# States 1 to 19 of images 1 to 3: the middle tile's running sum as an accumulating DMA

**Profile.** The page is one execution under the profiler, slowest core; times in us unless marked ns, Lnnn a source line. Parts: engine busy times, 40 slices in busy tenths (PEclk is TensorE's granted clock), DMA queues, the critical chain, the costliest instruction groups (busy, mean ns, idle before and its releaser), DMA issues.

```text
span 4384.7 us, 26784 instructions
## 1 busy us (share of the span) xinstructions
PE 3491.1 (80%) x9118; PEld 1639.4 (37%) x9228; DVE 3284.9 (75%) x2095; ACT 1996.2 (46%) x2071; POOL 3077.2 (70%) x1422
## 2 busy tenths in 40 slices
PE   5655666477898989476898998486998986989999
PEld 2222222145443433155343333254343432644443
DVE  5999899889788988889788889898898885110000
ACT  2433334344565656344656555444656554111111
POOL 3888788789788988798888888798899885000000
PEclk8777777678899999688999999687999998989999
DMA  2111111111232223111232232111232221012222
GB/s 82 51 47 44 48 43 60 48 34 56 78 103 96 99 96 104 54 39 56 92 101 94 96 111 81 55 40 72 96 104 90 98 96 61 22 43 72 79 72 72
DMA packets 79408, 316.22 MB, mean 72 GB/s; under 512 B 9244, under 2 KB 16284, under 8 KB 79272
## 3 DMA queue, kind: packets, MB, share of 16 engines
q1 hardware_dynamic: 79272, 314.51, 21.2%
HBM read 306.55 MB, written 7.93 MB: 72 GB/s over the span
## 4 chain that ended last, share of the span: by engine, by line
PE 32%; DVE 28%; ACT 16%; POOL 12%; issue 11%; another core or an unknown queue 0%; DMA 0%; SPq 0%; POOLq 0%; DVEq 0%; ACTq 0%
DVE h L964 17%; PE ps L1464 11%; PE ps L1482 9%; POOL h L503 6%; POOL acc L519 6%; ACT ps L626 6%; DVE dbu L949 5%; ACT L626 3%; PE ps L1198 3%; ACT hid L753 2%; PE ps L1327 2%; ACT L753 2%; PE ps L1380 1%; PE ps L1359 1%; DVE dtu L940 1%
## 5 line engine op out<-in xcount | busy, mean ns | idle before, releaser
L503 POOL TENSOR_TENSOR h<-h,cbc 128x1024 f32<-128x1024 f32 (+1 forms) x768 | 1572.8, 2052 | 519.3 <-DVE h L964 517.4
L964 DVE TENSOR_TENSOR_SCAN h<-ps,dbu 128x1024 f32<-128x1024 f32 x768 | 1756.1, 2287 | 185.7 <-ACT ps L626 155.9
L519 POOL TENSOR_TENSOR acc<-acc,h 128x1024 f32<-128x1024 f32 x620 | 1472.3, 2388 | 78.1 <-ACT acc L565 27.8
L626 ACT ACTIVATE ps<-dt,ch 128x1024 f32<-128x1024 f32 x768 | 858.7, 1118 | 1451.6 <-DVE h L964 1448.9
L1482 PE MATMUL ps<-hid,ring 128*128 128x512 f32 x2304 | 1081.6, 612 | 18.0 <-DVE tmp L929 9.4
L1464 PE MATMUL ps<-xln,ring 128*128 128x512 f32 x2304 | 1055.1, 603 | 27.6 <-ACT dt L616 24.1
L949 DVE TENSOR_TENSOR dbu<-dtu,ps 128x1536 f32<-128x1536 f32 (+2 forms) x576 | 897.9, 1559 | 157.5 <-PE ps L1293 127.5
L1464 PEld LDWEIGHTS ps<-xln,ring 128*128 128x128 f32 x2304 | 445.6, 194 | 568.5 <-issue 526.4
L1482 PEld LDWEIGHTS ps<-hid,ring 128*128 128x128 f32 x2304 | 447.8, 196 | 541.9 <-issue 512.1
L753 ACT ACTIVATE hid<-ps,b_sb 128x512 f32<-128x512 f32 x384 | 256.4, 686 | 454.0 <-PE ps L1464 452.3
L1293 PE MATMUL ps<-bcs,sel 128*128 128x512 bf16 (+2 forms) x503 | 196.1, 390 | 305.5 <-DVE dbu L949 222.4
(11 more groups left out here) (127 smaller groups left out, 2183.8 us busy)
## 6 DMA issues: line engine op xcount, KB each, us to landing
ring<-in_wpk SPq DMA_DIRECT2D x192, 768.0 KB, 4.2
cbc<-c_rows SPq DMA_DIRECT2D x256, 512.0 KB, 3.7
spare<-in_x SPq DMA_DIRECT2D x7, 1536.0 KB, 7.9
out<-x SPq DMA_DIRECT2D x4, 1536.0 KB, 6.2
ring<-qk_rows SPq DMA_DIRECT2D x4, 576.0 KB, 5.9
ring<-in_wqkv SPq DMA_DIRECT2D x4, 576.0 KB, 7.0
tmp<-in_gmat SPq DMA_DIRECT2D x4, 448.0 KB, 3.5
u<-in_x SPq DMA_DIRECT2D x1, 1536.0 KB, 8.0
```

The source lines that it names most:

```text
L503: pool.tensor_tensor(h[:, j, first:], h[:, j, first:], cbc[:, n % 2, first:], ALU.mult).then_inc(hc_done, 1)
L519: pool.tensor_tensor(acc[:, j, :], so_far[:, j, :], h[:, j, :], ALU.add).then_inc(acc_done, count)
L626: act.activation(banks(DA, 2), dt[:, k % 2, j, :], ACT.Exp, scale=nega[:, j, n + k * N:n + k * N + 1]).then_inc(da_done, 1)
L964: dve.tensor_tensor_scan(rev(h[:, j, :], k), rev(banks(DA, 2), k), rev(dbu[:, n % 2, j, :], k), 0.0, ALU.mult, ALU.add).then_inc(scan_done, 1)
```

**Timings so far.**

- time, median of 3 runs: 4386.78 us (4385.1 to 4387.33)
- the profiled execution: 4386.51 us, span 4384.7 us
- PE, DVE, ACT, POOL busy: 80%, 75%, 46%, 70% of the span
- mean granted TensorE clock: 0.884 of full speed
- L503 POOL product: x768, 1572.8 us, mean 2052 ns
- L519 POOL sum: x620, 1472.3 us, mean 2388 ns
- L964 DVE scan: x768, 1756.1 us, mean 2287 ns
- load of 512 KB by SyncE (`cbc<-c_rows`), issue to landing: 3.7 us
- chain of waits, by line: DVE h L964 17%, POOL h L503 6%, POOL acc L519 6%

**Computes.**

```
# u: 384 channels x 1024 positions of one image; A, dt, B, C of direction k
for k in range(4):
    for n in range(16):
        h[t] = h[t-1] * exp(dt[t] * A[n]) + dt[t] * u[t] * B[n, t]   # scan over the positions
        y   += h * C[n]                                             # product, then sum
out = layernorm(y) ...
```

**Modification.** In images 1 to 3, for 0 < k * 16 + n < 20, the middle tile's sum `acc[:, 1] += h[:, 1]` is a DMA from SBUF to SBUF with an addition, issued by GpSimd behind that tile's product, ahead of the first tile's sum. The DMA has a semaphore of its own, and each reader of `acc` or writer of `h` waits for the count that belongs to it. All other sums stay additions on GpSimd.

```diff
+        acc_dma = [sem(f"acc_by_dma_{j}") for j in range(CT)]
+        SUM_DMA = (1,)
...
+        def by_dma(b, k, n, j):
+            return b >= 1 and j in SUM_DMA and 0 < k * N + n < SIDE
...
+        def previous(b, k, n):
+            if n:
+                return b, k, n - 1
+            return (b, k - 1, N - 1) if k else (b - 1, K - 1, N - 1)
...
                 pool.wait_ge(hc_done, (kk * N + n) * CT + (j + 1))
+                if by_dma(b, k, n, j):
+                    done, count = sums[previous(b, k, n) + (j,)]
+                    pool.wait_ge(done, count)
+                    pool.dma_start(acc[:, j, :], h[:, j, :], accum_op=ALU.add).then_inc(acc_dma[j], 16)
+                    return
...
                         product(b, k, n, 0)
                         product(b, k, n, 1)
-                        total(b, k, n, 0, 1)
-                        total(b, k, n, 1, 1)
+                        if by_dma(b, k, n, 1):
+                            total(b, k, n, 1)
+                            total(b, k, n, 0)
+                        else:
+                            total(b, k, n, 0)
+                            total(b, k, n, 1)
                         product(b, k, n, 2)
-                        total(b, k, n, 2, 1)
+                        total(b, k, n, 2)
...
                 if is_int(b, 0) and j < SUM_PE:
                     dve.wait_ge(acc_pe, (k * N + n) * SUM_PE + (j + 1))
-                else:
-                    dve.wait_ge(acc_done, t + 1)
+                elif (b, k, n) != (0, 0, 0):
+                    done, count = sums[previous(b, k, n) + (CT - 1 if is_int(b, 1) and k == 0 and n == 0 else j,)]
+                    dve.wait_ge(done, count)
```

More of the change, by code:

```diff
@@ L310, in build, with count_sums @@
         LATER_USES = len(first_uses) - K * USES
+        def by_dma(b, k, n, j):
+            return b >= 1 and j in SUM_DMA and 0 < k * N + n < SIDE
+        def count_sums():
+            counts, by_pool, by_queue = {}, 0, [0] * CT
+            for b in range(NB):
+                for k in range(K):
+                    for n in range(N):
+                        for j in range(CT):
+                            if b == 0 and j < SUM_PE:
+                                continue
+                            if by_dma(b, k, n, j):
+                                by_queue[j] += 16
+                                counts[b, k, n, j] = acc_dma[j], by_queue[j]
+                            else:
+                                by_pool += 1
+                                counts[b, k, n, j] = acc_done, by_pool
+            return counts
+        def previous(b, k, n):
+            if n:
+                return b, k, n - 1
+            return (b, k - 1, N - 1) if k else (b - 1, K - 1, N - 1)
+        sums = count_sums()
         def pieces(m, part):
@@ L423, in image_loads @@
                 if k == GN_K and n == SUM_N - 2:
-                    sp.wait_ge(acc_done, (b * K + k) * (N * CT) + 3 * CT)
+                    sp.wait_ge(acc_done, sums[b, k, 1, CT - 1][1])
                     group_blocks()
@@ L503, in product, with total @@
                 pool.tensor_tensor(h[:, j, first:], h[:, j, first:], cbc[:, n % 2, first:], ALU.mult).then_inc(hc_done, 1)
-            def total(b, k, n, j, count):
+            def total(b, k, n, j):
                 kk = b * K + k
@@ L512, in total @@
                 pool.wait_ge(hc_done, (kk * N + n) * CT + (j + 1))
+                if by_dma(b, k, n, j):
+                    done, count = sums[previous(b, k, n) + (j,)]
+                    pool.wait_ge(done, count)
+                    pool.dma_start(acc[:, j, :], h[:, j, :], accum_op=ALU.add).then_inc(acc_dma[j], 16)
+                    return
                 if k == TURN and n == 0:
+                    if j in SUM_DMA and b:
+                        done, count = sums[b, k - 1, N - 1, j]
+                        pool.wait_ge(done, count)
                     pool.tensor_tensor(tmp[:, j, :].rearrange("p (w h) -> p w h", h=HH), turned_rows(acc[:, j, :]),
-                                       h[:, j, :].rearrange("p (w h) -> p w h", h=HH), ALU.add).then_inc(acc_done, count)
+                                       h[:, j, :].rearrange("p (w h) -> p w h", h=HH), ALU.add).then_inc(acc_done, 1)
                     return
                 so_far = tmp if k == TURN and n == 1 else acc
-                pool.tensor_tensor(acc[:, j, :], so_far[:, j, :], h[:, j, :], ALU.add).then_inc(acc_done, count)
+                pool.tensor_tensor(acc[:, j, :], so_far[:, j, :], h[:, j, :], ALU.add).then_inc(acc_done, 1)
             for k in range(K):
@@ L527, in _ @@
                         pool.wait_ge(acc_out, 2 * SUM_PE)
-                    total(0, k, n, SUM_PE, CT)
+                    total(0, k, n, SUM_PE)
             def image(b):
@@ L858, in _ @@
             dve.sem_inc(scan_done, CT)
-            dve.sem_inc(acc_done, CT)
             dve.sem_inc(acc_pe, SUM_PE)
@@ L1439, in side @@
                     if m == 0:
-                        pe.wait_ge(acc_done, b * (K * N * CT) + (K * N * CT + CT))
+                        for j in range(SUM_PE if b == 0 else 0, CT):
+                            done, count = sums[b, K - 1, N - 1, j]
+                            pe.wait_ge(done, count)
                         pe.wait_ge(y_read, b * E_B + 1)
```

**Estimate beforehand.** VectorE was taken to set the pace where the change acts; less stretching of its operations and fewer late sums would save 4 to 5 us an image, 12 to 15 in three, giving 4374 us, 8 times in 10 between 4350 and 4408.

**Outcome.** New time over old: 1.0037, so close to no change.

| | before | after |
|---|---|---|
| time, median | 4386.78 us (4385.1 to 4390.61) | 4403.41 us (4401.1 to 4405.12) |
| ratio to before | | 1.0037 (95%: 1.0025 to 1.0048) |
| profiled execution | 4384.7 us span | 4401.5 us span |

The change made the kernel 16.6 us slower (0.37%).

A forecast was written before the change was run, and what follows sets the result against it.

The forecast's parts named there:

- VectorE sets the pace in states 1 to 19: Image 1, 290 us: VectorE busy 258.66 us, GpSimd 251.17; scans waited only 0.4 us for GpSimd's sums.
- the 76 to 80% forecast: GpSimd's busy share in states 1 to 19 of image 1, predicted to fall from 87% to about this.
- The issue of the DMA costs GpSimd 1 to 1.5 us: On GpSimd, each DMA issue, estimated at 1 to 1.5 us, replaces an addition of 2.39 us a state.
- The DMA lands in 6 to 8 us: Middle tile's sum: landing estimated at 6 to 8 us, with 9.0 us from product's end to next scan.
- The strongest way to a slower kernel: DMA takes 10 to 11 us; some 40 tight states wait 1 to 2 us: about 4430 us; slower by over 0.2%: 0.26.
- VectorE operations whose operands all lie in SBUF last 18 to 20 us longer in each image: In each 290 us, all-SBUF VectorE operations stretch beside busy GpSimd; perhaps a fifth of 18 to 20 us comes back.
- the 12 to 15 us forecast: Gain over three images, 4 to 5 us each, from less VectorE stretching and the few late sums.

**Why the prediction was wrong.**

The forecast was 4374 us, 13 us faster; the kernel took 4403.41 us, 16.6 us more. The main cause: the scaled identity of the softmax, a short VectorE operation, waits for the end of the GpSimd instruction that it meets. The change moved GpSimd's order so that it met the start of one instead of its middle, and its mean went from 1263 to 2521 ns.

- *VectorE sets the pace in states 1 to 19, the stages that were changed, and its scans hardly wait for GpSimd, so relief of GpSimd shortens nothing by itself.* This held. GpSimd's busy time in the 290 us of image 1 fell from 251.17 to 221.19 us. It is 76% of the stretch, at the lower end of the 76 to 80% forecast, and VectorE was still busy for 260.84 us of it. The scans' wait for GpSimd's sums even rose, from 0.4 to 1.3 us; the first tile's sum now stands behind the issue of the DMA.
- *The issue of the DMA costs GpSimd 1 to 1.5 us.* A little less, 0.9 us: 0.3 us of waiting for the product, then 0.6 us to the next addition's start in the timeline.
- *The DMA lands in 6 to 8 us and so just fits into the 9.0 us until the middle tile's next scan.* Mis-sized on the safe side: it landed in 4.5 us. With an eighth of the bytes it landed in 2.4 us and the kernel took 4402.85 us, the same. The Trainium skill, page "DMA: Bandwidth & Descriptors", section "Anatomy of one DMA — SWDGE (gpsimd) path", gives about 2.0 us plus the bytes at 436 GB/s for a DMA issued from GpSimd; an estimate by that page is 3.2 us for 512 KB and 2.15 us for 64 KB, so the small one, at 2.4 us, nearly agrees, and the large one, which also adds, is 1.3 us above it.
- *The strongest way to a slower kernel is a DMA of 10 to 11 us, for which the scans wait.* It was not that way that came true: it landed in 4.5 us, and the profile shows no scan waiting for it.
- *VectorE operations whose operands all lie in SBUF last 18 to 20 us longer in each image because GpSimd is busy; its share falls by a tenth or so, so perhaps a fifth of that stretching comes back.* This is the step that failed. It took the stretching for something that goes with how busy GpSimd is. It is a wait until the end of one GpSimd instruction, so its size depends on where in GpSimd's order the VectorE operation starts. The scaled identity of the softmax starts at a fixed place of each state behind the scans. With the second sum gone, GpSimd began the product of the last tile, 2.35 to 2.65 us in the timeline, between 0.8 us ahead of that start and 0.2 us behind it, and the wait grew: 1263 to 2521 ns, eight times in an image, 29.4 us over the kernel. Between the first and the last of them each image lost 5.8 us, 17.3 us in all, which is about the measured loss.

That this is the main cause was shown by changing that operation alone. Cut to one column, which takes 214 ns beside the same GpSimd, it left the kernel with the DMAs at 4359.91 us and the kernel without them at 4373.95: the order of the two turned round. Kept whole but put where GpSimd is mostly idle, with a mean of 776 ns in place of 2521, it left the changed kernel at 4368.73 us. In the stages that the change touches that was 17 us less than in the changed kernel, and under 5 us less than in the kernel before. The length of this operation is not all that counts, though. Put 2.3 us later, behind the first tile's scan of the next state, it took 1944 ns, and the changed kernel took 4413.01 us; the scans then waited longer for ScalarE (10.8 us in image 1 against 7.5) and for GpSimd's sums (3.8 against 1.3); with the same move the kernel without the DMAs took 4403.29 us.

The Trainium skill, page "SBUF — State Buffer", section "SBUF: two separate sides", describes one pair of ports that GpSimd shares with those VectorE operations that run in a two-port mode or read two inputs from SBUF: an exclusive lock, which whoever starts first keeps for the whole instruction. The timelines here agree: all 24 scaled identities end 0.1 us behind a GpSimd instruction, as such a lock would have it. No run shows in which mode the scaled identity ran.

The other VectorE operations together did take some 12 us less, which is nearly the 12 to 15 us forecast, and the states ahead of the softmax gained 2.2 us an image. But this was not the forecast's mechanism either. In image 1, of three step inputs two took 1.19 us in both kernels or nearly so, and one went from 3.00 to 1.19 us; of three residual additions one grew from 3.09 to 4.35 us and one fell from 3.36 to 1.21. Each waits or does not, by where it meets GpSimd, and that the sum of these came out near the forecast is luck.

What stays open: the later states, whose code is the same, took 6.5 us more in the three images. There VectorE's waits for TensorE's rows were 31.5 us in image 1 against 28.8 before, and where those states ran 9 to 11 us shorter, in one image with the scaled identity cut to one column and in one with it put in GpSimd's gap, they were 22.9 us, at a granted clock of 0.96 of full speed against 0.94 to 0.95. So part of each comparison comes from how the later states happen to fall in with TensorE: over three images up to some 20 us, with the scaled identity in the gap against the changed kernel. What sets that was not tried. The 2.9 us ahead of image 1, in unchanged code, are not explained either. VectorE's waits ahead of the scans' inputs (`dbu`) whose end the profile cannot put down to an engine came to 34.6 us over the kernel against 29.3 before; with an eighth of the DMA's bytes they were 34.6 us too, so the transfers do not set them.

**What to carry to other kernels.**

Where VectorE operations wait for the end of GpSimd's instruction in progress, do not price relief of GpSimd by its busy share: lay both timelines side by side, shift GpSimd's by what the change takes out, and see what runs when the sensitive operation starts. A small such operation on the critical engine (0.29 us here) is best put where GpSimd waits for that same engine, for example right ahead of the scan that releases its next product. Such a move has to be measured all the same: one by 2.3 us cost 9.6 us here, and one by some 4 us gained 35, of which 17 in the changed stages. Taking 83 us of work from an engine off the critical path cost 16.6 us here, mainly because it shifted such a meeting by a microsecond.

**What the runs showed of the hardware.**

- A fp32 multiply of 128x128 in SBUF by a scalar took 0.29 us with GpSimd idle and up to 2.96 us beside it; the same with 128x1 took 0.21 us beside a GpSimd as busy. What makes the difference between these two widths was not tried. The scans, one of whose operands is in PSUM, took 2.28 us in either case.
- The wait can end between two GpSimd instructions that follow each other without a gap: started 0.5 us ahead of such a boundary, the scaled identity took 0.62 us. It did not end there if the operation started only 0.2 us ahead: started at 1003.14 with the boundary at 1003.35, it waited out the next instruction too.
- A DMA of 512 KB from SBUF to SBUF with fp32 addition landed in 4.5 us, against 3.7 us for a plain load of the same size by SyncE.
